# Transposing attention probabilities by sequence (64 rows) instead of by head pair (128 rows)

### Which function is being tuned?

```python
def _attn(q, k, v, causal):
    s = jnp.einsum('blhd,bmhd->bhlm', q, k)
    if causal:
        Lq, Lk = (s.shape[2], s.shape[3])
        mask = jnp.tril(jnp.ones((Lq, Lk), dtype=bool))
        s = jnp.where(mask, s, -jnp.inf)
    p = jax.nn.softmax(s, axis=-1)
    return jnp.einsum('bhlm,bmhd->blhd', p, v)
...
for each layer:
    x = x + _attn(norm(x) @ wq, norm(x) @ wk, norm(x) @ wv, causal) @ wo
    x = x + _attn(norm(x) @ wq, ctx @ wk, ctx @ wv, False) @ wo
    x = x + ffn(norm(x))
```

### What was edited?

The transposes of a unit are split by sequence: 16 transposes of 64 rows x 128 columns stand in place of 8 of 128 x 128. The rows of the first sequence go to one bank and those of the second to the other, in alternation. Both banks are taken before the first transpose, each is reported full after its eighth, and `pT` is laid out by sequence. The product with the values takes the same blocks as before from their new place, and waits for both copies before it begins; before, it waited for each half of the head pairs in turn. In the diff T is 64, P is 128, and HP, the head pairs, is 8.

```diff
--- before.py
+++ after.py
@@ -421,7 +421,7 @@
 
 
         probs = sb("probs", [P, 2, H * T])
-        pT = sb("pT", [P, 2, HP, P])
+        pT = sb("pT", [P, 2, 2, HP, T])
         att = sb("att", [P, 2, H * DKB])
         attT = sb("attT", [P, HP, P])
 
@@ -831,14 +831,14 @@
                     elif kind == "turn":
                         a, u = step[1:]
                         pe.wait_ge(exp_done, NU * a + u + 1)
-                        for half in range(2):
-                            job = step + (half,)
-                            bank = ring.take(pe, job)
-                            for c in range(4):
-                                hp = 4 * half + c
-                                i = nc.tensor.transpose(bank[:, c * P:(c + 1) * P],
-                                                        probs[:, u % 2, hp * P:(hp + 1) * P], ident)
-                            i.then_inc(ring.filled(job), 1)
+                        banks = [ring.take(pe, step + (b,)) for b in range(2)]
+                        for hp in range(HP):
+                            for b in range(2):
+                                tok = slice(b * T, (b + 1) * T)
+                                i = nc.tensor.transpose(banks[b][:, hp * T:(hp + 1) * T],
+                                                        probs[tok, u % 2, hp * P:(hp + 1) * P], ident[tok, tok])
+                                if hp == HP - 1:
+                                    i.then_inc(ring.filled(step + (b,)), 1)
                     elif kind == "pv":
                         a, u = step[1:]
                         s = u // 2
@@ -847,14 +847,14 @@
                             ring.wait_read(pe, ("v", a, s, b) if SITES[a]["wide"] else ("v", a, s))
                         if SITES[a]["wide"]:
                             banks = [ring.take(pe, step + (j,)) for j in range(2)]
+                            for b in range(2):
+                                ring.wait_read(pe, ("turn", a, u, b))
                             for hp in range(HP):
-                                if hp % 4 == 0:
-                                    ring.wait_read(pe, ("turn", a, u, hp // 4))
                                 for j in range(2):
                                     keys = slice(j * T, (j + 1) * T)
                                     for b in range(2):
                                         i = nc.tensor.matmul(banks[j][b * T:(b + 1) * T, hp * DKB:(hp + 1) * DKB],
-                                                             pT[keys, u % 2, hp, b * T:(b + 1) * T],
+                                                             pT[keys, u % 2, b, hp, :],
                                                              vW[keys, 2 * (u % 2) + b, hp, :],
                                                              start=True, stop=True)
                                     if hp == HP - 1:
@@ -862,15 +862,14 @@
                         else:
                             w = 2 * (DK + 1)
                             bank = ring.take(pe, step)
-                            for half in range(2):
-                                ring.wait_read(pe, ("turn", a, u, half))
-                                for c in range(4):
-                                    hp = 4 * half + c
-                                    for b in range(2):
-                                        i = nc.tensor.matmul(bank[b * T:(b + 1) * T, hp * w:(hp + 1) * w],
-                                                             pT[:, u % 2, hp, b * T:(b + 1) * T],
-                                                             v8[:, (2 * (u % 4) + b) * HP + hp, :],
-                                                             start=True, stop=True)
+                            for b in range(2):
+                                ring.wait_read(pe, ("turn", a, u, b))
+                            for hp in range(HP):
+                                for b in range(2):
+                                    i = nc.tensor.matmul(bank[b * T:(b + 1) * T, hp * w:(hp + 1) * w],
+                                                         pT[:, u % 2, b, hp, :],
+                                                         v8[:, (2 * (u % 4) + b) * HP + hp, :],
+                                                         start=True, stop=True)
                             i.then_inc(ring.filled(step), 1)
                     elif kind == "out_turn":
                         a, u = step[1:]
@@ -1110,7 +1109,7 @@
                         wait_pv(act, a, u)
                         for half in range(2):
                             bank = ring.wait_filled(act, step + (half,))
-                            nc.scalar.activation(pT[:, u % 2, 4 * half:4 * half + 4, :], bank, ACT.Copy)\
+                            nc.scalar.activation(pT[:, u % 2, half].rearrange("p h t -> p (h t)"), bank, ACT.Copy)\
                                 .then_inc(ring.read(step + (half,)), 1)
                     elif kind == "out_turn":
                         a, u = step[1:]
```

### Where does the old version spend its time?

One profiled execution on the slowest core, in us unless ns is written; L12 is line 12 of the kernel. 1 busy time (PEld: TensorE's weight loads), 2 busy tenths in 40 slices (PEclk: granted clock), 3 DMA queues, 4 the chain that ended last, 5 costly groups with the idle time before them and its releaser, 6 DMA issues.

```text
span 599.8 us, 18459 instructions; the slowest of 8 cores (582.2 to 599.8 us)
## 1 busy us (share of the span) xinstructions
PE 552.9 (92%) x7381; PEld 437.3 (73%) x7388; DVE 461.6 (77%) x1081; ACT 322.8 (54%) x655; POOL 244.9 (41%) x354
## 2 busy tenths in 40 slices
PE   6887889999999999999997999999999877789997
PEld 3665767687788878779775778788887766567776
DVE  5898988988978787788758999969999876125563
ACT  3655775445444435435344567588988525226653
POOL 0145564440141040111889856478444336102341
PEclk9999999999999999999999999999999858589999
DMA  8613102000020000000004700000000001201113
GB/s 161 213 40 141 38 2 90 2 3 2 3 61 4 1 3 1 2 3 2 2 1 165 204 3 3 2 3 2 3 3 2 2 2 41 47 1 38 53 38 102
DMA packets 11283, 22.29 MB, mean 37 GB/s; under 512 B 2472, under 2 KB 9008, under 8 KB 10272
## 3 DMA queue, kind: packets, MB, share of 16 engines
q1 hardware_dynamic: 10208, 19.05, 11.3%
q0 software_dynamic: 992, 2.06, 1.0%
HBM read 18.52 MB, written 3.88 MB: 37 GB/s over the span
## 4 chain that ended last, share of the span: by engine, by line
PE 70%; DVE 13%; issue 7%; POOL 4%; ACT 3%; DMA 2%; SPq 0%; POOLq 0%; DVEq 0%; ACTq 0%
PE work L732 9%; PE work L900 6%; PE work L839 6%; PE work L754 5%; PE work L870 4%; DVE top L1359 4%; PE work L967 3%; PE work L856 3%; PE work L741 3%; PE sc L789 3%; PE work L917 3%; PE work L984 3%; PE work L994 2%; PE work L886 2%; PE sc L817 2%
## 5 line engine op out<-in xcount | busy, mean ns | idle before, releaser
L1619 POOL TENSOR_SCALAR rstd<-stat 128x2 f32<-128x2 f32 x52 | 11.8, 227 | 225.4 <-DVE stat L1227 224.7
L1113 ACT ACTIVATE pT<-work 128x512 f32<-128x512 f32 x128 | 69.1, 595 | 57.0 <-PE work L839 56.8
L1104 ACT ACTIVATE probs<-probs 128x1024 f32<-128x1024 f32 x64 | 67.3, 1056 | 27.0 <-DVE probs L1363 26.8
L1359 DVE TENSOR_REDUCE top<-sc 128x16 f32<-128x1024 f32 x64 | 77.8, 1216 | 5.0 <-PE sc L817 3.3
L1363 DVE TENSOR_TENSOR probs<-sc,top 128x1024 f32<-128x1024 f32 x64 | 78.4, 1224 | 2.3
L1643 POOL TENSOR_SCALAR rows_out<-raw,stat,rstd 128x128 f32<-128x128 f32 x88 | 69.7, 801 | 2.2
L839 PE MATMUL work<-const,probs 128*128 128x128 f32 x512 | 69.2, 280 | 0.7 <-DVE scaled L1396 0.4
L839 PEld LDWEIGHTS work<-const,probs 128*128 128x128 f32 x512 | 57.7, 143 | 11.7 <-issue 8.3
L870 PEld LDWEIGHTS work<-v,pT 128*64 128x64 f32 x1536 | 50.7, 141 | 10.9 <-issue 7.6
L870 PE MATMUL work<-v,pT 128*64 128x18 f32 x1536 | 54.7, 214 | 2.8 <-ACT pT L1113 1.9
L732 PE MATMUL work<-hT,w_sb 128*128 128x256 f32 x192 | 48.2, 382 | 0.4 <-ACT hT L1048 0.4
(11 more groups left out here) (189 smaller groups left out, 1135.9 us busy)
## 6 DMA issues: line engine op xcount, KB each, us to landing
w_sb<-weights SPq DMA_DIRECT2D x3, 2048.0 KB, 8.9
w_sb<-weights SPq DMA_DIRECT2D x2, 1024.0 KB, 7.0
row<-rows SPq DMA_DIRECT2D x1, 1344.0 KB, 12.2
w_sb<-weights SPq DMA_DIRECT2D x1, 1280.0 KB, 5.4
xs<-no_rows SPq DMA_DIRECT2D x1, 1263.5 KB, 20.8
c_tok<-xs SPq DMA_DIRECT2D x19, 66.5 KB
probs<-ys SPq DMA_DIRECT2D x3, 256.0 KB, 4.9
w_sb<-weights SPq DMA_DIRECT2D x1, 516.0 KB, 4.3
```

What stands on the lines that cost most here:

```text
L1104: nc.scalar.activation(probs[:, u % 2, :], probs[:, u % 2, :], ACT.Exp, scale=float(dk) ** -0.5).then_inc(exp_done, 1)
L1113: nc.scalar.activation(pT[:, u % 2, 4 * half:4 * half + 4, :], bank, ACT.Copy)\
L1359: link(nc.vector.tensor_reduce(top[:, u % 2, :].rearrange("p (g j) -> p g j", g=RG), S4, X_AXIS, ALU.max))
```

### What were the times without the change?

| what | value |
|---|---|
| time, median of 3 (lowest to highest) | 598.71 us (598.18 to 600.55) |
| span of the profiled execution, slowest core | 599.8 us |
| spans of all cores | 582.2 to 599.8 us |
| TensorE busy, products | 552.9 us, 92% |
| TensorE busy, weight loads (beside products) | 437.3 us, 73% |
| VectorE, ScalarE, GpSimd busy | 461.6, 322.8, 244.9 us |
| chain that ended last, by engine | TensorE 70%, VectorE 13%, issue 7%, GpSimd 4%, ScalarE 3% |
| of it the transposes of line 839 | 6% |

### What happened to the run time?

The kernel now needs 5.3% more time.

| what | before | changed |
|---|---|---|
| time, median of 6 (lowest to highest), first comparison | 601.60 us (598.18 to 629.17) | 648.67 us (630.04 to 660.66) |
| ratio to the kernel before | | 1.0532, interval 1.0461 to 1.0602 |
| time, median, second comparison, with its own executions of the kernel before | 603.94 us (of 7) | 629.29 us (of 6; lowest 624.83) |
| ratio to the kernel before in the second comparison | | 1.0382, interval 1.0316 to 1.0447 |
| profiled spans of cores 0 to 3 | 597.6 to 599.8 us | 604.6 to 610.9 us |

What follows compares the result with a forecast made beforehand. TensorE was taken to bound the kernel in the attentions. Bursts 0.3 us shorter over 64 units give 20 us; some 70% of 20 to 26 us, or 15 us, arrives, giving 584 us, range 573 to 598 us.

Steps and rivals of the forecast that it cites:

- That TensorE bounds the kernel in the attentions: Attentions, before 490 us: TensorE busy 149.14 of 150 us and 180.29 of 190, so a shorter transpose burst is mostly on the path.
- That a burst of transposes shrinks from 1.07 to 0.76 us: Each unit's transposes: about 70 ns per pair instead of 110, 0.3 us less per unit, 20 us of TensorE over 64 units.
- The 26 us that the forecast used as an upper value: TensorE gain from the transposes: upper end of 20 to 26 us, of which some 70% was counted.
- That some 30% of the gain is lost: Copies and product with the values: some 70% of 20 to 26 us arrives, 15 us; VectorE has 13 to 19% to spare.
- The rival that was named: Transposes: weight loads of the halves don't overlap, no gain per pair, later product costs 0.1 us per unit; slower, chance 0.08.
- Its 28 ns per load of 64 columns: Weight loads in the transposes: 28 ns per 64 columns, so 56 ns per 128 columns and 112 ns for two in turn.

### Why was the prediction wrong?

The forecast was a gain of 15 us, to 584 us, with 598 us as the upper end; the kernel became slower. The measured time was 648.67 us, with a ratio of 1.0532 to the kernel before, and 629.29 us in a second comparison, with a ratio of 1.0382.

**The main cause is that the overlap of ScalarE's copies with TensorE's work was lost.** The change fills the two banks together and lets the product with the values wait for both copies; before, the first bank was copied while the second was being filled, and the product could begin after the first copy. A kernel with the old 128-row transposes and only these waits took 623.46 us against 601.93 us, a ratio of 1.0347 (1.0275 to 1.0418), where the full change in its second comparison had 1.0382 (1.0316 to 1.0447). The wait for both copies alone gave 611.36 us, that is 9 us; filling both banks together gave the other 12 us. In the changed kernel's trace, TensorE waits for the copies ahead of these products 25 times on core 0, 18.3 us in all, before 8 times and 2.3 us; with the old transposes and only these waits it is 25 times and 19.3 us.

**Step by step.**
- That TensorE bounds the kernel in the attentions is right for the kernel before, with 149.14 of 150 us busy from 150 to 300 us, but it was read as if a shorter burst would pass through. TensorE was that full because the copies lay under its work: with the old transposes and only the new waits it is busy for 145.52 us of that stretch.
- That a burst of transposes shrinks from 1.07 to 0.76 us is right: it measured 0.72 us, and the distance from the start of a burst to the next work fell from 0.93 to 0.65 us in the median. Over the 61 bursts that were compared it gave 13.1 us back on core 0, not 20. The 26 us that the forecast used as an upper value has no working of its own.
- That some 30% of the gain is lost because the copies take 1.08 us after the burst and the product with the values waits for both: this is the step that failed. It names the right mechanism and puts 5 to 8 us on it; the waits cost some 21 us. The reading under it is wrong too. The 1.08 us are those of both copies, and in the kernel before they began 0.38 us ahead of the burst's end (442.17 against 442.55 us) and ended 0.70 us after it; this overlap is what the change takes away, and in a unit of the changed kernel the copies end 1.14 us after the burst. The unit that was read, from 441 us, also had its product start at 443.46 us, after both copies had ended at 443.25 us, so that the wait for both showed no cost there. In another, at 363 us, the product started 0.34 us ahead of the end of the second copy. The shorter burst does not bring the copies forward either: in this unit the first one starts 0.78 us after the burst's start in place of 0.69.
- Missing from the sum: going into 64-row work and back. One 64-row transpose ahead of each unit's eight old ones, with nothing else changed, took 619.3 us, a ratio of 1.0293 (1.021 to 1.0376); the bursts grew by 0.19 us each and 3.1 us were added ahead of them. In the changed kernel the distance ahead of a burst grew by 0.095 us in the median where full 128-row, 128-column work stands ahead of it (41 of 61 bursts), and by nothing in the median where work of another shape does (20), which the old bursts followed with a change of shape already. The Trainium skill, "TensorEngine Tiling (Array Packing)", section Key Properties, says that a change of the tiling mode drains TensorE. These distances agree with that rule, which the forecast didn't use: a border costs more only where there was no change of shape before.
- Missing too: the granted clock. From 20 to 80 us core 4 had 1.00 before and 0.89 changed; over all cores it was 0.94 to 1.00 before, 0.97 to 1.00 with the old transposes and the same waits, and 0.80 to 0.91 changed.
- The rival that was named, weight loads of the two halves one after the other with 605 us, had the right sign for the wrong reason: the sixteen loads take 0.58 us in the new trace, where two in turn would be 0.9 us or more. (Its 28 ns per load of 64 columns are 32 ns by the row that it names, 1.01 us for 32.)

**What stays of the faster bursts.** Against the kernel with the old transposes and the same waits, the changed one is 13.9 us better on core 0 in the distances from the bursts and worse by 16.2 us elsewhere up to the end of the attentions (ahead of the bursts 4.1, after the products 6.4, others 6.3, ahead of the products 0.6 better). On core 4 the sums over the kernel before are 24.4 us with the old transposes and 23.1 us changed. Over all cores the medians of these sums are about 20 us with the old transposes and about 24 us changed. So the 64-row form alone gives nothing here and rather costs a few us.

Part of where the faster bursts went can be read. Of the 4.1 us ahead of the bursts 3.2 us lie at the 41 borders with full 128-row, 128-column work. From 90 to 300 us on core 0, where both kernels have a granted clock of 1.00, the bursts gave 4.1 us and the rest took 3.9 us, so that the clock is not needed to explain it there: 2.7 us of it lie in two units of the layer with 64-wide heads, where TensorE stood for 1.05 and 1.13 us inside the product with the values and waited for nothing that the profile shows. These stops came back in the second trace (1.32 and 1.13 us) and are missing with the old transposes; their cause is open. From 20 to 90 us, where the clock fell, the rest took 5.3 us against 2.7 us from the bursts. How those 5.3 us divide between the clock and the borders was not separated. From 300 to 490 us the bursts gave 6.8 us and the rest took 5.6 us, which was not divided either.

**What stays open.** In the first comparison the changed kernel was higher than in the second (lowest 630.04 and 624.83 us), and its cores 4 to 7 are 30 us and more above those of before, while the span of core 0 grew by only 7.0 us. The attentions don't tell the two groups of cores apart: up to their end core 0 is 19.7 us late and core 4 23.1 us. What differs is the stretch after them, with the experts. In the first trace of the changed kernel it took 94 to 96 us on cores 0 to 3, at a mean granted clock of 0.93, and 106 to 112 us on cores 4 to 7, at 0.86 to 0.90. In the traces of the kernel before, of the kernels with the old transposes and of the changed kernel in the second comparison it is the other way round: 105 to 113 us on cores 0 to 3 and 94 to 100 us on cores 4 to 7. So in the first comparison the longer stretch fell on other cores than in the second, and the two ratios differ in more than the change. Why it did was not found.

### What carries over to other kernels?

When one engine fills two buffers and another empties them, filling them side by side makes the fill faster and the first one available later: look for when the first buffer is ready and what lay under its copy, and count units, not one sample. Here the first copy started no earlier with a burst a third shorter. A narrower form of a product pays at its borders with full ones, here where one followed the other directly; its own rate is not its price. Look at what stands before and after it. Before a mechanism that is named is priced at "some of the gain", count in how many units it binds: here TensorE waited for the copies 8 times before and 25 times after, in 64 units.

### What did the runs show of the hardware?

- Pairs of 64-row transposes with 128 columns do run side by side: 16 in 0.72 us, against 8 of 128 rows in 1.07 us; a single one takes 0.27 us, which leaves (0.72 - 0.27) / 7 = 0.06 us for a further pair.
- A single one between full-height work takes 0.20 us to the next start.
- Going from full 128-row, 128-column work into 64-row transposes costs 0.095 us in the median (41 borders); after work of another shape the 64-row transposes start no later than the 128-row ones did (20 borders).
- Small products with 64 weight columns and 18 moving ones gain from alternating between the column halves: 32 in 1.11 us alternated, 1.80 us in order of halves.
- The granted clock from 20 to 80 us on core 4 was 0.97 to 1.00 in the four kernels with 128-row transposes (one of them with a single 64-row one ahead of each eight), and 0.89, 0.83, 0.81 and 0.82 in the four traces with 64-row ones, though TensorE was busy for 50.6 to 53.9 of 60 us in these and 50.5 to 53.2 in the others. The mean mixes stretches at the two levels of 1.2 and 2.4 GHz. Why the form does this was not found.
